# Node scores split 416 to 364 between TensorE and VectorE, and a copy inside DRAM issued from ScalarE's queue

## The chip, the cores and the metric

The kernel runs on one core of a Trainium2 chip. The metric is the time of one execution on the device in microseconds (us). Before the change three runs gave 1009.33, 1010.29 and 1013.35 us, median 1010.29. The core's engines each have their own list of instructions and meet through semaphores: TensorE (PE in the profile, its weight loads PEld), VectorE (DVE), ScalarE (ACT), GpSimd (POOL) and SyncE (SP), which only issues DMAs. ScalarE and GpSimd issue DMAs too.

## The reference

One layer of a graph network with attention, on 100,000 nodes of 64 features and 50,000 edges of 16 features, in float32:

```python
x_t = x @ W2.T
ar = (x * att_r).sum(-1)                     # a score for every node
er = ar[dst]
f_srt = concatenate([x[src], edge_attr]) @ W1.T
el = (f_srt * att_l).sum(-1)                 # a score for every edge
e = leaky_relu(er + el, 0.01)
alpha = exp(e - segment_max(e, dst)[dst]);  alpha = alpha / segment_sum(alpha, dst)[dst]
h = segment_sum(x_t[src] * alpha, dst)
out = layernorm(h + bias) * gamma + beta
return layernorm(x + out)
```

The edges come sorted by destination; a branch that sorts them is there for other inputs and is not entered.

## The kernel before, in words

The nodes lie as 128 partitions of 780 columns (and 160 nodes left over), the edges as 98 partitions of 512. A run has a head, a main loop over blocks of 128 edges, and a tail over tiles of 52 node columns that normalizes and writes the output. The change lies in the head.

The head makes `ar`, the score of each node, in two ways at once. VectorE takes the first `XN * XTILES` columns: for each tile, loaded by SP into one of three buffers `xe`, it multiplies by the row `att_r` (`node_scores`, four multiplications of at most 7 columns) and sums over the features. TensorE takes the other `TX * TXTILES` columns: a tile lies in one of three buffers `xp`; a chunk of 8 columns is transposed into PSUM in four matrix operations (`transposes`), ScalarE copies it to SBUF (`transposed`, L712), and TensorE multiplies it with `att_r` (`node_products`, L884). ScalarE issues the load of the next tile when a tile's last chunk is copied (L417).

At the same time VectorE compacts edges and nodes by bit masks. ScalarE converts each mask to 16 bits (nine for edges, L720, ten for nodes, L748), and between these casts stand fixed numbers of chunk copies, the constants `X_...`. When the node masks are done, the slots of the nodes go to DRAM (`node_slot`). When all node scores are there (L760), they go to DRAM and back (`node_ar`), VectorE shifts them to their places (L1244), they go to DRAM again (`ar_rows`), GpSimd fetches a window of them for each partition (the row window), TensorE sums these into rank order (L933), the result goes to DRAM (`rank_ar`), and GpSimd fetches a window of that for each edge partition (the rank window). VectorE needs it for the edge stage from L1280 on, whose end lets the main loop begin: source scores (L1164), softmax and sums.

GpSimd issues 392 row gathers (L654), one for each edge block, into a ring of 260 columns in `xs`; the ring's free places serve the head as buffers too. Its windows (L608) stand between the gathers at places given by a table, `AT`. A gather also waits, at `EMS`, for the edge masks that lie in the ring from there on and, at `XPS`, for the last product of TensorE's part (`s_xm`), since the `xp` buffers lie there.

SP first issues the loads of the indices, then the weights, then one copy of all edge features inside DRAM, into `attr_rows` (L456), which VectorE reads much later. Then it waits for the flag that tells whether the edges are sorted, and issues the first tiles of node features. The index conversion on VectorE (L1013) waits for seven loads of `dst`; everything else in the head follows it, GpSimd's first gather among it (through `s_srcb`).

Of the kernel before, what the change touches and what calls it, by code (L numbers as in the profile page):

```python
# [5 lines left out]
def gnn_resnorm(nc, x, src, dst, edge_attr, W1, W2, att_l, att_r, bias, gamma, beta, out):  # L6
# [5 lines left out]
    EDGES, DE = edge_attr.shape  # L12
# [23 lines left out]
    assert XP * 4 == EXTRA and XP <= P  # L36
    QN = TN // 4
    QUADS = TW // 4 + 1
    XN, XTILES = 25, 12
    TX, TXTILES = 24, 20  # L40
    XC0 = XN * XTILES
    assert XC0 + TX * TXTILES == TW
    X_ENDS, X_PAIR, X_CAT, X_LAST, X_NODE, X_MASK = 8, 3, 4, 2, 10, 2
    TXC = TX // 8
    NXC = TXC * TXTILES

# [32 lines left out]
    def blocks_in(n):  # L79
        us = [UNITS[u] for u in units_in(n)]  # L80
        return us[0][0], us[0][1], us[-1][2]
# [3 lines left out]
    for r, (k, b0, b1, lo) in enumerate(ROUNDS):  # L85
        n = min(n for n in range(NG) if blocks_in(n)[0] == k and blocks_in(n)[2] > b0)
# [17 lines left out]
    attr_rows = nc.dram_tensor("attr_rows", (EP * EW, DE), f32).ap()  # L104

    ctx = ExitStack()
    with ctx:
# [3 lines left out]
        def sem(name):  # L111
            return ctx.enter_context(nc.semaphore(name))
# [77 lines left out]

        EMS, XPS = 46, 117
        em32 = [flat[0:EP, EMS * E1 + b * EW:EMS * E1 + (b + 1) * EW].bitcast(i32) for b in range(EBITS)]
        xp = [flat[:, XPS * E1 + b * TX * D:XPS * E1 + (b + 1) * TX * D] for b in range(3)]
        XT = XPS * E1 + 3 * TX * D
# [62 lines left out]
        s_attr = sem("s_attr")  # L259
# [122 lines left out]
        def over(row, n, width=D):  # L382
            return row.unsqueeze(1).broadcast_to([row.shape[0], n, width])
# [4 lines left out]
        def cut(n, size):  # L388
            return [slice(a, min(a + size, n)) for a in range(0, n, size)]
# [25 lines left out]
        def x_for_tensor(eng, t):  # L415
            c = XC0 + t * TX
            eng.dma_start(xp[t % 3], x[0:P * TW, :].rearrange("(p n) f -> p n f", p=P)[:, c:c + TX, :].rearrange(  # L417
                "p n f -> p (n f)")).then_inc(s_xp[t % 3], 16)
# [6 lines left out]
        def _(sp):  # L425
# [27 lines left out]
            for h in range(2):  # L453
                with nc.allow_non_contiguous_dma(reason="one number for each partition"):
                    sp.dma_start(att2[h * D:(h + 1) * D, h:h + 1], att_r.unsqueeze(1)).then_inc(s_att, 16)
            sp.dma_start(attr_rows[0:EDGES, :].rearrange("(p n) f -> p (n f)", p=125),  # L456
                         edge_attr.rearrange("(p n) f -> p (n f)", p=125)).then_inc(s_attr, 16)

            with unsorted(sp):
                def halves(to, a):  # L460
# [81 lines left out]
            for n in range(NG):  # L542
                k, b0, b1 = blocks_in(n)
                _, banks, j = gview(n)
                sp.wait_ge(s_u, n + 1)
                sp.dma_start(slot_of[k, HALO:SB, b0:b1, :],
                             rowsu[n % 3][:, 0:banks, 0:j, :].rearrange("p b j f -> p (b j) f")
                             ).then_inc(s_hw[n % 3], 16)
# [19 lines left out]
        def _(pool):  # L568
# [65 lines left out]
                pool.wait_ge(s_rar, 16)  # L634
                window(er0[:, 0:EW + 1], rank_ar[:, :], smi[0:EP, 0:1], s_ewin)

            AT = {32: end_windows, 50: rank_rows, 57: node_windows, 64: halo_windows, 121: ar_windows, 133: edge_windows}
            assert max(AT) < ZONE

            pool.wait_ge(s_srcb, 1)  # L640
            for c, (a, z) in enumerate(CHUNKS):
                for g in range(a, z):
                    if g in AT:
                        AT[g]()
                    if g == EMS:
# [43 lines left out]
        def _(act):  # L689
# [4 lines left out]

            tiny_bias = sc[:, 6:7]

            act.wait_ge(s_ready, 1)
            act.wait_ge(s_src, 16 * 3)
            A.copy(t1[:, 0:EW], srci[:, 0:EW]).then_inc(s_srcf, 1)
# [7 lines left out]
            def transposed(n):  # L707
                for k in range(next_xc[0], next_xc[0] + n):
                    act.wait_ge(s_xtp, k + 1)
                    if k >= 2:  # L710
                        act.wait_ge(s_xm, k - 1)
                    A.copy(xt2[k % 2], psA[:, k % 2, :]).then_inc(s_xt, 1)  # L712
                    if k % TXC == TXC - 1 and k // TXC + 3 < TXTILES:
                        x_for_tensor(act, k // TXC + 3)
                next_xc[0] += n
# [30 lines left out]
            for i, b in enumerate(range(NBITS - 1, -1, -1)):  # L746
                act.wait_ge(s_nm, i + 1)
                A.copy(nmask[b], (nm0, nm1)[i % 2].bitcast(i32)).then_inc(s_nmc, 1)  # L748
                transposed(X_MASK)
            act.wait_ge(s_ns, 1)  # L750
            act.dma_start(node_slot.rearrange("(p n) w -> p (n w)", p=P), nu).then_inc(s_nsw, 16)
            act.wait_ge(s_nsw, 16)
# [233 lines left out]
        def _(dve):  # L986
# [3 lines left out]
            def step(ins):  # L990
                ins.then_inc(s_v, 1)
                count[0] += 1
                dve.wait_ge(s_v, count[0])

            def done(ins, s, value):
                ins.then_inc(s, 1)
                dve.wait_ge(s, value)
# [138 lines left out]
            def node_scores(n):  # L1136
                for b in range(next_x[0], next_x[0] + n):
                    dve.wait_ge(s_xe[b % 3], 16 * (b // 3 + 1))
                    for c in cut(XN, 7):
                        ins = V.tensor_tensor(xe[b % 3][:, c, :], xe[b % 3][:, c, :], over(arow, c.stop - c.start),  # L1140
                                              ALU.mult)
                    step(ins)
                    V.tensor_reduce(arx[:, b * XN:(b + 1) * XN], xe[b % 3], AX, ALU.add).then_inc(s_xeu, 1)
                next_x[0] += n

            node_scores(3)

            dve.wait_ge(s_catc, 1)
            done(V.tensor_scalar(diag[:, 0, 0:EP], ident[0:EP, 0:EP], pairs[:, EW - 1, 0:1], None, ALU.mult), s_last, 1)
            node_scores(1)  # L1150
            dve.wait_ge(s_lastp, 1)
            step(V.tensor_scalar(wide, psT[:, 0, 0:EP], colf[:, 2:3], None, ALU.is_gt))
            step(V.tensor_reduce(sm[:, 4:5], wide, AX, ALU.add))
# [15 lines left out]
                    prod_read[0] = count[0]  # L1169
                next_c[0] += n  # L1170

            node_scores(1)
            dve.wait_ge(s_rwin, 16)
            step(V.tensor_scalar(wider[:, 0:EW], rowwin.rearrange("p (n w) -> p n w", w=2)[:, :, 0], colf[:, 2:3], None,
                                 ALU.is_gt))
# [293 lines left out]
```

## Time and profile before

| | us |
|---|---|
| median of three runs | 1010.29 |
| the profiled execution | 1009.7 |
| its span in the profile | 1008.0 |
| VectorE busy | 761.0 |
| GpSimd busy | 639.5 |
| ScalarE busy | 494.7 |
| TensorE busy (matmul) | 397.6 |

The span runs from the first to the last instruction of the profiled execution; 1.7 us of its time lie around it. Times in the rows below are counted from the span's start. VectorE is the busiest engine over the whole run, but the head, the loop and the tail have different limits, so a share of the whole says little about one of them.

### The profile page before, as it was taken

How to read it: one execution, taken by the hardware profiler on the slowest of the kernel's cores; microseconds unless marked ns; L12 is line 12 of the kernel's file. 1: busy time of each engine (PE TensorE's matmuls, PEld its weight loads, DVE VectorE, ACT ScalarE, POOL GpSimd, SP SyncE). 2: the span in 40 equal slices, each digit the busy share in tenths (PEclk: the TensorE clock that was granted, in tenths of full speed). 3: DMA queues.
4: the chain of work that ended last, by engine and by line, in shares of the span. 5: the costliest groups of instructions: out<-in, count | busy, mean ns of one | idle time of the engine just before them, and what ended most of it. 6: DMA issues, size and time to landing. Idle time of an engine off the chain costs nothing.

```text
span 1008.0 us, 9706 instructions
## 1 busy us (share of the span) xinstructions
PE 397.6 (39%) x2364; PEld 369.0 (37%) x2364; DVE 761.0 (76%) x2127; ACT 494.7 (49%) x1343; POOL 639.5 (63%) x657
## 2 busy tenths in 40 slices
PE   1998898610668666666667750000000000000000
PEld 0987898600568665565557740000000000000000
DVE  7975967299798888998998853056889999999700
ACT  1331332100444444454554432000199999999998
POOL 4777877447777777777777302677777877773000
PEclk9995555555787777777877755555555555555555
DMA  5977339421133222232322210258789999999413
GB/s 190 352 255 250 117 117 299 128 66 31 42 65 72 63 58 65 65 68 60 73 61 65 53 34 10 72 124 202 166 228 271 264 295 273 275 278 265 155 68 137
DMA packets 90303, 144.35 MB, mean 143 GB/s; under 512 B 64410, under 2 KB 65485, under 8 KB 87968
## 3 DMA queue, kind: packets, MB, share of 16 engines
q0 software_dynamic: 27472, 67.51, 27.9%
q1 hardware_dynamic: 59170, 59.84, 18.4%
q10 hardware_dynamic: 3604, 16.38, 4.9%
q8 instruction: 19, 0.31, 0.1%
q14 instruction: 38, 0.31, 0.1%
HBM read 100.85 MB, written 46.03 MB: 146 GB/s over the span
## 4 chain that ended last, share of the span: by engine, by line
DVE 29%; POOL 27%; PE 19%; issue 11%; ACT 9%; DMA 3%; SPq 0%; ACTq 0%; DVEq 0%; POOLq 0%
POOL xs L608 13%; PE psA L952 6%; POOL home L608 6%; DVE yard L1320 5%; POOL xs L654 5%; PE psG L884 5%; PE psG L963 4%; ACT home L849 4%; ACT xs L849 3%; DVE prod L1164 3%; PE psA L896 3%; DVE elb L1167 3%; DVE yard L1341 2%; DVE st L1328 2%; POOL xs L669 2%
## 5 line engine op out<-in xcount | busy, mean ns | idle before, releaser
L654 POOL DMA_INDIRECT xs<-in_x_dram,srcb x392 | 396.5, 1012 | 135.4 <-issue 124.8
L849 ACT ACTIVATE xs<-xs,arx 128x64 f32<-128x64 f32 x520 | 173.3, 426 | 2.1 <-DVE arx L1441 2.1
L608 POOL DMA_INDIRECT xs<-slot_rows,qidx x130 | 124.4, 957 | 44.3 <-issue 39.3
L952 PE MATMUL psA<-yard,xs 128*65 128x128 f32 x784 | 125.8, 320 | 26.7 <-DVE yard L1320 25.7
L952 PEld LDWEIGHTS psA<-yard,xs 128*65 128x65 f32 x784 | 108.4, 165 | 34.7 <-DVE yard L1320 31.5
L963 PE MATMUL psG<-w,yard 65*128 65x129 f32 x784 | 113.4, 300 | 0.0
L884 PEld LDWEIGHTS psG<-att,xs 128*128 128x128 f32 x480 | 106.3, 324 | 9.8 <-ACT xs L712 9.8
L1320 DVE TENSOR_SCALAR yard<-iota,lrb,wb 128x128 f32<-128x128 f32 x392 | 107.4, 360 | 0.5
L963 PEld LDWEIGHTS psG<-w,yard 65*128 65x128 f32 x784 | 107.3, 216 | 1.0
L884 PE MATMUL psG<-att,xs 128*128 128x2 f32 x480 | 100.2, 331 | 8.6 <-ACT xs L712 8.6
L849 ACT ACTIVATE home<-home,arx 128x64 f32<-128x64 f32 (+1 forms) x264 | 88.0, 426 | 0.9 <-DVE arx L1441 0.9
L712 ACT COPY xs<-psA 128x512 f32<-128x512 f32 x60 | 34.9, 587 | 95.4 <-PE psA L896 88.4
L789 ACT COPY yard<-psA 65x384 f32<-65x384 f32 x132 | 61.1, 463 | 34.8 <-PE psG L963 27.4
L608 POOL DMA_INDIRECT home<-slot_rows,qidx x66 | 63.4, 960 | 20.1 <-issue 20.1
L1416 DVE COPY_PREDICATED xs<-psT,xs 128x1664 f32<-128x1664 int32 x10 | 20.0, 2001 | 66.0 <-DMA xs<-slot_rows,qidx 65.9
L896 PE MATMUL psA<-ident,xs 128*128 128x128 f32 x240 | 63.5, 419 | 9.8 <-DMA xs<-in_x_dram 9.8
L1426 DVE BATCH_NORM_STATS2 prod<-xs 128x6 f32<-128x64 f32 x520 | 66.6, 207 | 0.0
L693 ACT ACTIVATE arx<-arx,eps 128x52 f32<-128x52 f32 (+1 forms) x16 | 5.3, 330 | 115.6 <-DVE arx L1433 115.6
L693 ACT ACTIVATE st<-st,sc 128x6 f32<-128x6 f32 (+1 forms) x68 | 20.4, 300 | 81.7 <-DVE st L1328 81.6
L896 PEld LDWEIGHTS psA<-ident,xs 128*128 128x128 f32 x240 | 52.1, 253 | 11.5 <-issue 11.4
L1328 DVE TENSOR_REDUCE st<-yard 128x6 f32<-128x390 f32 (+1 forms) x68 | 36.5, 537 | 25.8 <-ACT yard L800 25.8
L608 POOL DMA_INDIRECT prod<-slot_rows,hidx x12 | 11.4, 952 | 59.5 <-DMA slot_rows<-prod 56.2
(258 smaller groups left out, 776.7 us busy)
## 6 DMA issues: line engine op xcount, KB each, us to landing
xs<-in_x_dram POOLq DMA_DIRECT2D x20, 832.0 KB, 11.1
out_dram<-xs SPq DMA_DIRECT2D x10, 1664.0 KB, 8.8
xs<-in_x_dram ACTq DMA_DIRECT2D x17, 768.0 KB, 4.2
slot_rows<-yard SPq DMA_DIRECT2D x64, 192.0 KB
yard<-in_x_dram SPq DMA_DIRECT2D x12, 800.0 KB, 7.8
home<-in_x_dram POOLq DMA_DIRECT2D x10, 832.0 KB, 12.3
out_dram<-home SPq DMA_DIRECT2D x5, 1664.0 KB, 8.7
xs<-in_x_dram,srcb POOLq DMA_INDIRECT x392, 2.4
```

The source lines that it names most:

```text
L608: gp.indirect_dma_start(to, None, table, bass.IndirectOffsetOnAxis(ap=numbers, axis=0)).then_inc(s, 16)
L654: gp.indirect_dma_start(xs[:, g % RING, 0:D], None, x[:, :], bass.IndirectOffsetOnAxis(ap=srcb[:, g:g + 1], axis=0)).then_inc(s_gs[c % GS] ...
L712: A.copy(xt2[k % 2], psA[:, k % 2, :]).then_inc(s_xt, 1)
L789: A.copy(agg[u % 3][:, 0:(b1 - b0) * BK], psA[0:E1, u % 2, 0:(b1 - b0) * BK]).then_inc(s_agg, 1)
L849: ins = A.activation(wt[i % WR][0:np_, j, :], wt[i % WR][0:np_, j, :], ACT.Identity, bias=fin[i % 2][0:np_, 2, j:j + 1], scale=fin[i % 2][ ...
L884: ins = T.matmul(psG[0][:, 1, c:c + 2], xt2[k % 2][:, j * P:(j + 1) * P], att2[:, :], start=True, stop=True)
L896: ins = T.transpose(psA[:, k % 2, j * P:(j + 1) * P], xp[t % 3][:, a:a + P], ident[:, :])
L952: ins = T.matmul(psA[0:E1, u % 2, j * BK:(j + 1) * BK], xs[:, (k * EP + b0 + j) % RING, :], hotw[u % 4][:, j, :], start=True, stop=True)
L963: ins = T.matmul(psG[n % 2][:, i, j * G:(j + 1) * G], agg[u % 3][:, j * BK:(j + 1) * BK], w65[:, :], start=True, stop=True)
L1320: ins = V.tensor_scalar(hotw[u % 4][:, j, :], iota[:, 0:BK], lrb[:, g:g + 1], wb[:, g:g + 1], ALU.is_equal, ALU.mult)
L1328: V.tensor_reduce(st[n % 2][:, 0, 0:w].rearrange("p (b j) -> p b j", j=j), sqr[n % 2][:, 0:banks, 0:j, :], AX, ALU.add).then_inc(s_var, 1)
L1426: ins = V.bn_stats(b6[:, j, :], y[:, j, :])
```

## The change

The tiles of both parts get other sizes: VectorE 14 tiles of 26 columns, 364, and TensorE 26 tiles of 16 columns, 416 (chunks of 8 columns: 60 before, 52 now). The numbers of chunks between ScalarE's casts and of VectorE's tiles between its waits change with them. In the ring the edge masks move from column 46 to 69 and the `xp` buffers from 117 to 140, and with them the two waits of the gathers. GpSimd's windows move in its table. The copy of the edge features inside DRAM leaves SP's queue and becomes ScalarE's first instruction.

```diff
-    XN, XTILES = 25, 12
-    TX, TXTILES = 24, 20
+    XN, XTILES = 26, 14
+    TX, TXTILES = 16, 26
...
-    X_ENDS, X_PAIR, X_CAT, X_LAST, X_NODE, X_MASK = 8, 3, 4, 2, 10, 2
+    X_ENDS, X_PAIR, X_CAT, X_LAST, X_NODE = 8, 3, 4, 1, 10
...
-        EMS, XPS = 46, 117
+        EMS, XPS = 69, 140
...
-            sp.dma_start(attr_rows[0:EDGES, :].rearrange("(p n) f -> p (n f)", p=125),
-                         edge_attr.rearrange("(p n) f -> p (n f)", p=125)).then_inc(s_attr, 16)
...
-            AT = {32: end_windows, 50: rank_rows, 57: node_windows, 64: halo_windows, 121: ar_windows, 133: edge_windows}
+            AT = {31: end_windows, 46: rank_rows, 54: node_windows, 62: halo_windows, 128: ar_windows, 138: edge_windows}
...
+            act.dma_start(attr_rows[0:EDGES, :].rearrange("(p n) f -> p (n f)", p=125),
+                          edge_attr.rearrange("(p n) f -> p (n f)", p=125)).then_inc(s_attr, 16)
             act.wait_ge(s_ready, 1)
...
                 A.copy(nmask[b], (nm0, nm1)[i % 2].bitcast(i32)).then_inc(s_nmc, 1)
-                transposed(X_MASK)
+                transposed(1 + i % 2)
...
-            node_scores(3)
+            node_scores(4)
 
             dve.wait_ge(s_catc, 1)
             done(V.tensor_scalar(diag[:, 0, 0:EP], ident[0:EP, 0:EP], pairs[:, EW - 1, 0:1], None, ALU.mult), s_last, 1)
-            node_scores(1)
             dve.wait_ge(s_lastp, 1)
...
-            node_scores(1)
+            node_scores(2)
             dve.wait_ge(s_rwin, 16)
```

GpSimd's list from the node window (`xs<-rank_pairs`, 128x1564) over the row window (`xs<-ar_rows`) to the rank window (`ce<-rank_ar`), before. L654 are row gathers, `s_xm` counts the node products of TensorE:

```order
L608 DMA xs<-rank_pairs,smi 128x1564 [waits s_nidx]
L654 DMA xs<-in_x_dram,srcb 128x64 x7
L608 DMA hwin<-rank_pairs,smi 98x6 x4
L654 DMA xs<-in_x_dram,srcb 128x64 x53
L654 DMA xs<-in_x_dram,srcb 128x64 [waits s_xm]
L654 DMA xs<-in_x_dram,srcb 128x64 x3
L608 DMA xs<-ar_rows,smi 128x1536 [waits s_arrow]
L654 DMA xs<-in_x_dram,srcb 128x64 x12
L608 DMA ce<-rank_ar,smi 98x513 [waits s_rar]
```

The same place now (the lines of the file have moved by two):

```order
L606 DMA xs<-rank_pairs,smi 128x1564 [waits s_nidx]
L652 DMA xs<-in_x_dram,srcb 128x64 x8
L606 DMA hwin<-rank_pairs,smi 98x6 x4
L652 DMA xs<-in_x_dram,srcb 128x64 x7
L652 DMA xs<-in_x_dram,srcb 128x64 [waits s_emc,s_ends]
L652 DMA xs<-in_x_dram,srcb 128x64 x58
L606 DMA xs<-ar_rows,smi 128x1536 [waits s_arrow]
L652 DMA xs<-in_x_dram,srcb 128x64 x10
L606 DMA ce<-rank_ar,smi 98x513 [waits s_rar]
L652 DMA xs<-in_x_dram,srcb 128x64 x2
L652 DMA xs<-in_x_dram,srcb 128x64 [waits s_xm]
```

The wait for `s_xm` has moved from ahead of both windows to behind both, and the row window and the rank window stand seven and five gathers later.

ScalarE's list at the first node masks, before: L748 casts a mask, L712 copies transposed chunks, L417 issues a load of a feature tile.

```order
L748 CAST home<-home 128x782
L712 COPY xs<-psA 128x512 x2
L417 DMA xs<-in_x_dram 128x1536
L748 CAST home<-home 128x782
L712 COPY xs<-psA 128x512 x2
L748 CAST home<-home 128x782
```

And now, where the same instructions have the lines L749, L713 and L417:

```order
L749 CAST home<-home 128x782
L713 COPY xs<-psA 128x512
L417 DMA xs<-in_x_dram 128x1024
L749 CAST home<-home 128x782
L713 COPY xs<-psA 128x512 x2
L417 DMA xs<-in_x_dram 128x1024
L749 CAST home<-home 128x782
L713 COPY xs<-psA 128x512
L749 CAST home<-home 128x782
```

Between two casts stand one and two chunk copies in turn, where there were always two.

The start of ScalarE's list, now; before, it began with the table load that waits for the source indices:

```order
L686 UNCONDITIONAL_BRANCH [waits barrier_Pool_Activation_PE_DVE_SP_release]
L696 DMA attr_rows<-in_edge_attr_dram 64x12500
L700 ACT_TABLE_LOAD [waits s_src]
L700 CAST ce<-ce 98x512 [waits s_ready]
L702 CAST srcb<-psT 128x392 [waits s_srct]
```

The copy of 64 pieces of 12,500 words stands ahead of every wait for data.

## Rows read from the trace of the kernel before

**Rows 1.** Page, part 4: the chain that ended last, by engine.

```profile
DVE 29%; POOL 27%; PE 19%; issue 11%; ACT 9%; DMA 3%; SPq 0%; ACTq 0%; DVEq 0%; POOLq 0%
```

**Rows 2.** Timeline of ScalarE: start, duration, what, [idle before it <- releaser].

```profile
104.11 0.84 ACT L748 CAST home<-home 128x782 int16<-128x782 int32 x1 [14.42 <-DVE home L1221]
...
145.64 0.85 ACT L748 CAST home<-home 128x782 int16<-128x782 int32 x1
...
190.16 0.59 ACT L712 COPY xs<-psA 128x512 f32<-128x512 f32 x1 [1.87 <-PE psA L896]
193.36 0.56 ACT L760 COPY arx<-psG 128x480 f32<-128x480 f32 x1 [2.62 <-PE psG L884]
```

**Rows 3.** Timeline of VectorE through the head, same columns.

```profile
4.84 0.43 DVE L1013 CAST ce<-ce 98x514 f32<-98x514 int32 x1 [1.58 <-DMA ce<-in_dst_dram]
...
54.87 2.02 DVE L1140 TENSOR_TENSOR yard<-yard,rows 128x448 f32<-128x448 f32 x4
...
58.66 2.02 DVE L1140 TENSOR_TENSOR yard<-yard,rows 128x448 f32<-128x448 f32 x4
...
146.59 0.57 DVE L1227 TENSOR_SCALAR home<-home 128x782 int32<-128x782 int32 x1 [6.22 <-ACT home L748]
...
200.33 9.49 DVE L1244 COPY_PREDICATED home<-home 128x781 f32<-128x781 int16 x10 [17.55 <-DMA home<-node_ar]
...
235.06 0.46 DVE L1280 TENSOR_SCALAR ce<-iota,ce 98x513 f32<-98x513 f32 x1
...
246.38 1.29 DVE L1164 TENSOR_TENSOR prod<-xs,vrow 128x512 f32<-128x512 f32 x2
```

**Rows 4.** Timeline of GpSimd: gathers (L654) and windows (L608), same columns.

```profile
13.25 1.24 POOL L654 DMA_INDIRECT xs<-in_x_dram,srcb  x1 [9.60 <-issue]
...
140.49 0.94 POOL L654 DMA_INDIRECT xs<-in_x_dram,srcb  x1 [0.30 <-issue]
...
185.67 0.94 POOL L654 DMA_INDIRECT xs<-in_x_dram,srcb  x1 [0.30 <-issue]
193.60 0.94 POOL L654 DMA_INDIRECT xs<-in_x_dram,srcb  x1 [6.99 <-PE psG L884]
...
213.72 1.22 POOL L608 DMA_INDIRECT xs<-ar_rows,smi  x1 [15.43 <-DMA ar_rows<-home]
...
230.92 1.25 POOL L608 DMA_INDIRECT ce<-rank_ar,smi  x1 [0.30 <-issue]
```

**Rows 5.** DMA issues: what, issuing queue, count, KB each, us from issue to landing.

```profile
attr_rows<-in_edge_attr_dram SPq DMA_DIRECT2D x1, 3125.0 KB, 14.3
...
ce<-rank_ar,smi POOLq DMA_INDIRECT x1, 3.5
```

**Rows 6.** Timeline of SP's queue: the first load, and the copy.

```profile
1.54 0.40 SPq L428 DMA_DIRECT2D ce<-in_dst_dram  x1
...
10.03 0.59 SPq L456 DMA_DIRECT2D attr_rows<-in_edge_attr_dram  x1
```

**Rows 7.** A stretch of the copy: busy by engine, PEclk, DMA share, GB/s last.

```profile
14.00:16.00 2.00, 0.00 (x0) 0.00 (x0) 1.93 (x4) 0.00 (x0) 1.69 (x2) 1.00 0.89 375
```

**Rows 8.** Landing of L654's gathers: started in 30 to 47, then in 250 to 300.

```profile
DMA to landing us min/median/max: 3.5/5.1/6.7
...
DMA to landing us min/median/max: 2.3/2.4/3.8
```

**Rows 9.** Waits of VectorE: for what, total us, times, longest.

```profile
DVE prod L1164 <- DMA xs<-in_x_dram,srcb: 1.1, 1, 1.1
```

**Rows 10.** L654 by stretch: length, GpSimd busy (gathers), PEclk, DMA share, GB/s.

```profile
94.00:141.00 47.00, 33.41 (x24) 0.50 0.41 131
141.00:187.00 46.00, 34.95 (x36) 0.50 0.79 236
```

## Prediction, written before the result

> **What bounds the kernel now.** I read the chain that ended last first, then the waits of GpSimd, then the engines' timelines through the head of the program, the stretch up to the first source scores at 246.38 us; the diff touches nothing behind it. The chain has no single owner: VectorE 29%, GpSimd 27%, TensorE 19% [rows 1]. So the worth of an edit has to be read from the stage in which it lies.
>
> In the head, look at three lines that meet. ScalarE empties one transposed chunk of 512 columns every 0.59 + 1.87 = 2.46 us, always waiting for TensorE, and after the last one copies the node scores at 193.36 [rows 2]. They go to DRAM and back, and VectorE, idle for 17.55 us by then, goes on at 200.33 and does not stop until the edge stage at 235.06 and the main loop at 246.38 [rows 3]. GpSimd issues row gathers throughout, and its windows stand at fixed places among them: it idles 6.99 us for the last node products and 15.43 us for the row window's data, 22.4 us in all, the only long waits it has before the tail [rows 4]. The rank window is issued at 230.92 and lands 3.5 us later, at 234.4, just before VectorE comes for it at 235.06 [rows 3, 4, 5]. So GpSimd's line is hidden by 0.6 us: whoever speeds up TensorE and VectorE here meets GpSimd next.
>
> **The change part by part.** *TensorE.* 60 chunks become 52: 8 x 2.46 = 19.7 us less. Between the first and the last of the ten node-mask casts lie 145.64 - 104.11 = 41.5 us with two chunks after each [rows 2]; with one and two in turn the nine intervals cost 1.5 x 2.46 = 3.7 us each, 33 us, so 8.4 us less. VectorE can supply the masks that fast: it waited 6.22 us at the stage's end for ScalarE's casts [rows 3], and that wait goes. Behind the slot write 12 chunks are left instead of 15, another 7.4 us. Together the node scores are complete about 16 us earlier, if the mask stage starts where it did.
>
> *VectorE.* 14 tiles of 26 columns replace 12 of 25. A tile takes 58.66 - 54.87 = 3.79 us [rows 3], so the new one 3.94 and the whole 55.2 - 45.5 = 9.7 us more. It is hidden: VectorE's idle at 146.59 and 200.33 alone makes 23.8 us [rows 3], and seven tiles (27.6 us) after the masks end some 8 us before TensorE's part. One tile goes ahead of the last-pair step and fills a wait there. Without that cover the change would give back the 9.7 us.
>
> *GpSimd's places.* The node-product wait moves from gather 117 to gather 140, behind both windows, and is met there. The row window moves from 121 to 128, the rank window from 133 to 138. Now GpSimd runs through. 36 gathers from 140.49 to 185.67 have a pitch of 45.18 / 35 = 1.29 us, so gather 117 would start at 186.96; eleven more at 1.31 (between the windows 17.20 - 1.52 us hold 12) put the row window at 201.4 instead of 213.72 [rows 4]. With ten gathers between the windows, 17.20 - 2 x 1.31 = 14.6 us later, the rank window is issued at 216.0, lands at 219.5, and VectorE starts the edge stage at 219.6 instead of 235.06: 15.4 us earlier. VectorE itself would be ready there 16 us earlier, so the two lines still nearly meet, with GpSimd the later one once its own start slips (next part).
>
> *The copy.* The 3,125 KB copy inside DRAM leaves SP's queue, where it was issued at 10.03 behind the index loads, and becomes ScalarE's first instruction, which waits for nothing and so goes out at about 1 us, beside SP's first index load at 1.54 [rows 6]. On ScalarE nothing waits behind it but the conversion of the sources, which needs those loads anyway. On SP the first feature tiles move up but stand behind the flag, which is worked out from the same loads; the edge-mask casts, not these tiles, pace the first transposes, so I put nothing on it. The DMA engines moved 375 GB/s while the copy ran in the kernel before [rows 7]: 3.2 MB are 8.5 us. The copy is 64 pieces of 50,000 B, four for each engine at some 2.1 us, while each of SP's loads puts a few small pieces on the same engines. No row shows the index loads beside the copy. From below: 0 us, if small pieces pass. From above: they land only after the copy; it took 14.3 us to land [rows 5], so from 1 us to 15.3 instead of the 4.84 at which VectorE had its indices [rows 3], 10.5 us late. What small transfers met beside saturated engines: gathers landed in 5.1 us against 2.4 [rows 8], 2.7 us each, with the 6 KB rows of feature tiles beside them, not 50 KB pieces. Seven loads that must all land, one after the other in one ring, will need more turns than the copy has pieces, so I take the end of the copy's data, 1 + 1 + 8.5 = 10.5 us, and 0.4 for the last small ones: 10.9 - 4.84 = 6 us. VectorE's first comparison, the sources and GpSimd's first gather at 13.25 [rows 4] all hang on it, so GpSimd's line moves by the whole 6 us, and the rank window, four gathers earlier on a line 6 us late, leaves the mask stage where it was, as assumed above.
>
> The Trainium skill (DMA: Bandwidth & Descriptors, "Issuing engines are not separate DMA queues") says that DMAs of ScalarE, SP and GpSimd run on the same 16 engines and interleave, whoever issued them. It speaks against the hope that another queue takes the copy out of the way, and the slower gathers of rows 8 agree. The same page ("Queues, rings and completion order") has each engine take turns between queues, a packet at a time; by that, if one turn drained all the small pieces of SP's ring, the loads would lose one or two pieces of the copy, 2 to 4 us, which is the first rival below.
>
> *Sum,* against the profiled execution's own 1009.7 us (span 1008.0, 0.6 below the median of 1010.29): 15.4 earlier at the edge stage, less 6.0 for the late indices, makes 9.4. In the main loop VectorE waited 1.1 us for a gather [rows 9]; GpSimd, without its 22.4 us of waits, is further ahead and that goes: 10.5 us. 1009.7 - 10.5 = 999.2, beside the median 999.8. I forecast 1000 us.
>
> **The rivals.** *Small loads pass the copy.* The indices come 2 us late or less; gain 15.4 - 2 + 1.1 = 14.5, 995 us. For it: seven loads landed within 3.3 us of the first issue [rows 3, 6], and gathers beside full queues did land. Against it: every piece of the copy is eight times as long as those beside the gathers.
>
> *The copy holds everything.* The loads come only after its landing, 10.5 us late or a little more; gain 15.4 - 10.5 + 1.1 = 6 down to 2.5 if their own 3.3 us come on top: 1004 to 1007.5, 1006 in the middle. The rebalancing works and the copy spends it. For it: all engines are full while it runs [rows 7].
>
> *Slower: the gathers stretch.* Between 94 and 141, beside VectorE's bit work on the node masks, a gather was busy 33.41 / 24 = 1.39 us, 1.69 with its issue, against 1.29 later [rows 10, 4]. The 57 gathers from 140 us up to the rank window now run beside VectorE at work (more node tiles, the predicated shifts, the edge terms) where GpSimd used to wait. At 1.69 they would cost 57 x 0.4 = 23 us: 1000 + 23 = 1023 us. It decides from a pitch of 1.29 + 10.5 / 57 = 1.48 us. Against it: from 141 to 187, where VectorE ran six node tiles behind its start at 146.59 [rows 3], a gather was busy 34.95 / 36 = 0.97 us [rows 10].
>
> **How the numbers follow.** The forecast with its step sizes has 0.60, small loads passing 0.22, the copy holding everything 0.12, stretched gathers 0.06. About 0.5%, 5 us, is what can be told from no change: faster means under 1005.2 us. The first has 0.95 of its weight there, the second all, the third a third: 0.57 + 0.22 + 0.04 = 0.83. Slower, over 1015.3, has 0.05, and 0.12 is left between. The range goes from 994, where the loads lose under a microsecond, to 1006, the middle of the third case.
>
> **What would show it.** In the new trace VectorE's first index conversion should start near 10.8 instead of 4.84, and GpSimd's first gather near 19 instead of 13.25. GpSimd should have no idle before the row window, which is issued near 207, the rank window near 222, and VectorE should now wait some 6 us for it before the edge stage, near 225.5. The last copy of node scores should stand near 177 and the first source scores near 237. The prediction is wrong in its largest guess if the index conversion starts before 7.5 or after 14; in its mechanism if VectorE meets the rank window without a wait, or if GpSimd's pitch leaves 1.25 to 1.4 us.

## The result, and the profile after

The changed kernel takes 1008.03 us (median of 14 runs, 1005.09 to 1009.9) beside 1010.71 for the kernel before on the same chip (14 runs): a ratio of 0.9963, with a 95% interval of 0.9946 to 0.998. It is faster by some 3 us, which is within the 0.5% that counts as no change. Forecast were 1000 us and a range of 994 to 1006; the prediction was wrong. The profiled execution took 1005.09 us (span 1003.4), the lowest of its runs, so its trace stands 2.9 us below the median, and differences under 3 us in the whole time are not read from it.

The chain that ended last, by engine, in the kernel after:

```profile
POOL 33%; DVE 29%; issue 12%; PE 12%; ACT 9%; DMA 3%; SPq 0%; DVEq 0%; ACTq 0%; POOLq 0%
```

Against [rows 1] TensorE's share fell from 19% to 12% and GpSimd's rose from 27% to 33%. That is the trade that the prediction expected: TensorE's part of the node scores no longer ends last, GpSimd's line does. How late that line is has to be read from the timelines. First VectorE in the kernel after (start, duration, what, idle time before it and its releaser in brackets, as in all timelines below):

```profile
14.15 0.43 DVE L1014 CAST ce<-ce 98x514 f32<-98x514 int32 x1 [10.89 <-DMA ce<-in_dst_dram]
...
145.14 0.57 DVE L1227 TENSOR_SCALAR home<-home 128x782 int32<-128x782 int32 x1
...
190.85 9.54 DVE L1244 COPY_PREDICATED home<-home 128x781 f32<-128x781 int16 x10 [8.29 <-DMA home<-node_ar]
...
232.56 0.49 DVE L1280 TENSOR_SCALAR ce<-iota,ce 98x513 f32<-98x513 f32 x1 [6.75 <-DMA ce<-rank_ar,smi]
...
243.93 1.29 DVE L1164 TENSOR_TENSOR prod<-xs,vrow 128x512 f32<-128x512 f32 x2
```

Beside [rows 3]: the index conversion, the first line, starts at 14.15 instead of 4.84, 9.3 us late. The shifts (L1244) start 9.5 us earlier than before nevertheless, so the rebalancing more than makes up for the late start there; VectorE's wait of 6.22 us at the end of the mask stage (L1227) is gone. But at L1280 VectorE now stands idle for 6.75 us, where it had not waited at all, and starts only 2.5 us earlier than before (232.56 against 235.06). The 2.5 us remain at the first source scores (243.93 against 246.38).

ScalarE in the kernel after, its queue's first line (ACTq) included:

```profile
0.83 0.62 ACTq L696 DMA_DIRECT2D attr_rows<-in_edge_attr_dram  x1
...
110.39 0.84 ACT L749 CAST home<-home 128x782 int16<-128x782 int32 x1 [9.44 <-DVE home L1221]
...
142.12 0.84 ACT L749 CAST home<-home 128x782 int16<-128x782 int32 x1 [1.59 <-DVE home L1221]
...
179.57 0.51 ACT L761 COPY arx<-psG 128x416 f32<-128x416 f32 x1 [2.62 <-PE psG L885]
```

Beside [rows 2]: the ten mask casts start 6.3 us later, take 31.7 us instead of 41.5 between the first and the last, and from the last of them to the last copy of node scores it is 37.5 us instead of 47.7. The node scores are complete 13.8 us earlier although the stage began late. Of these, 4.1 us are lost right behind: from the issue of their write to DRAM to the issue of the read back it takes 7.2 us (180.11 to 187.28), where it took 3.1 (193.95 to 197.03). So the shifts gain 9.5 us and not 13.8.

SP's queue in the kernel after:

```profile
1.55 0.42 SPq L428 DMA_DIRECT2D ce<-in_dst_dram  x1
...
9.11 3.94 SPq L452 DMA_DIRECT2D rows<-in_L_gnn_att_r_dram  x1
```

The first index load is issued as early as before [rows 6]. Some eight microseconds on, the load of `att_r` (one row for every partition, 32 KB) takes SP 3.94 us to issue, where the loads at this place took 0.4 to 0.6, as if its queue were backed up. And here is when the DMA engines got to the small pieces. The table by stretch, kernel after (length, the five engines' busy time, granted clock, DMA share, GB/s):

```profile
2.00:3.00 1.00, 0.00 (x0) 0.00 (x0) 0.55 (x2) 0.00 (x0) 0.84 (x2) 1.00 2.05 700
...
4.00:5.00 1.00, 0.00 (x0) 0.00 (x0) 0.00 (x0) 0.00 (x0) 0.00 (x0) 1.00 1.50 600
...
6.00:7.00 1.00, 0.00 (x0) 0.00 (x0) 0.00 (x0) 0.00 (x0) 0.00 (x0) 1.00 1.69 573
...
9.00:10.00 1.00, 0.00 (x0) 0.00 (x0) 0.00 (x0) 0.00 (x0) 0.00 (x0) 1.00 2.29 670
10.00:11.00 1.00, 0.00 (x0) 0.00 (x0) 0.00 (x0) 0.00 (x0) 0.00 (x0) 1.00 0.18 52
11.00:12.00 1.00, 0.00 (x0) 0.00 (x0) 0.00 (x0) 0.00 (x0) 0.00 (x0) 1.00 0.21 62
12.00:13.00 1.00, 0.00 (x0) 0.00 (x0) 0.00 (x0) 0.00 (x0) 0.00 (x0) 1.00 0.68 182
13.00:14.00 1.00, 0.00 (x0) 0.00 (x0) 0.00 (x0) 0.00 (x0) 0.00 (x0) 1.00 0.48 136
```

The table counts a piece whole in the stretch in which it starts (so a share can be over 1). The four bursts are the copy's four pieces for each engine: they start at about 2, 4, 6 to 8 and 9 to 10 us. The last burst is 670 KB, some 13 pieces, in 2.29 x 16 = 36.6 us of engine time, 2.7 us each, so most of it runs to about 12.5 (an estimate from the table). Next to nothing starts beside it from 10 to 12; from 12 to 14 us the remaining small pieces do (182 and 136 GB/s), and at 14.15 VectorE has its indices. All compute engines are idle from 4 to 14 us. The copy itself landed 12.7 us after its issue, at about 13.5:

```profile
attr_rows<-in_edge_attr_dram ACTq DMA_DIRECT2D x1, 3125.0 KB, 12.7
```

Last GpSimd in the kernel after:

```profile
20.91 1.24 POOL L652 DMA_INDIRECT xs<-in_x_dram,srcb  x1 [17.25 <-ACT srcb L702]
...
63.13 0.97 POOL L606 DMA_INDIRECT xs<-end_rows,smi  x1 [1.82 <-DMA end_rows<-pairs]
...
86.71 1.08 POOL L606 DMA_INDIRECT xs<-rank_pairs,smi  x1 [1.91 <-DMA rank_pairs<-pairs]
...
215.07 0.99 POOL L606 DMA_INDIRECT xs<-ar_rows,smi  x1 [0.30 <-issue]
...
229.28 0.95 POOL L606 DMA_INDIRECT ce<-rank_ar,smi  x1 [0.30 <-issue]
```

Beside [rows 4]: the first gather starts 7.7 us later, at 20.91, two early windows now wait 1.8 and 1.9 us for data that they used to find ready, and the row window, which stood idle for 15.43 us before, comes with none, at 215.07: later than the 213.72 of the kernel before. Only the rank window is earlier, by 1.6 us, since fewer gathers stand between the two.

### The profile page after: what moved, and what is told of

Read it like the earlier page. It is cut to its first block, busy times and chain, and to the rows that moved or that the text cites. A ratio compares the mean times of both kernels' runs of the same rounds, so it can differ in the third digit from the quotient of the medians.

```text
span 1003.4 us, 9522 instructions
## 1 busy us (share of the span) xinstructions
PE 380.4 (38%) x2268; PEld 347.9 (35%) x2268; DVE 770.5 (77%) x2137; ACT 490.1 (49%) x1335; POOL 640.6 (64%) x657
## 3 DMA queue, kind: packets, MB, share of 16 engines
q1 hardware_dynamic: 59378, 57.95, 17.9%
## 4 chain that ended last, share of the span: by engine, by line
POOL 33%; DVE 29%; issue 12%; PE 12%; ACT 9%; DMA 3%; SPq 0%; DVEq 0%; ACTq 0%; POOLq 0%
POOL xs L606 13%; POOL xs L652 10%; POOL home L606 6%; DVE yard L1320 6%; PE psA L953 5%; ACT home L850 4%; PE psG L964 4%; ACT xs L850 3%; DVE prod L1164 3%; DVE elb L1167 3%; DVE yard L1341 3%; DVE st L1328 2%; POOL xs L667 2%; DVE yard L1343 1%; DMA ce<-in_dst_dram 1%
## 5 line engine op out<-in xcount | busy, mean ns | idle before, releaser
L964 PE MATMUL psG<-w,yard 65*128 65x129 f32 x784 | 111.3, 297 | 0.0
L885 PEld LDWEIGHTS psG<-att,xs 128*128 128x128 f32 x416 | 92.8, 327 | 14.3 <-ACT xs L713 14.1
L885 PE MATMUL psG<-att,xs 128*128 128x2 f32 x416 | 88.9, 336 | 11.3 <-ACT xs L713 11.3
L713 ACT COPY xs<-psA 128x512 f32<-128x512 f32 x52 | 30.1, 584 | 54.7 <-PE psA L897 48.9
L897 PE MATMUL psA<-ident,xs 128*128 128x128 f32 x208 | 55.6, 423 | 0.0
L1328 DVE TENSOR_REDUCE st<-yard 128x6 f32<-128x390 f32 (+1 forms) x68 | 36.6, 539 | 23.2 <-ACT yard L801 23.1
L897 PEld LDWEIGHTS psA<-ident,xs 128*128 128x128 f32 x208 | 45.7, 255 | 2.2 <-issue 2.0
```

What stands on the lines that cost most here:

```text
L885: ins = T.matmul(psG[0][:, 1, c:c + 2], xt2[k % 2][:, j * P:(j + 1) * P], att2[:, :], start=True, stop=True)
L897: ins = T.transpose(psA[:, k % 2, j * P:(j + 1) * P], xp[t % 3][:, a:a + P], ident[:, :])
L964: ins = T.matmul(psG[n % 2][:, i, j * G:(j + 1) * G], agg[u % 3][:, j * BK:(j + 1) * BK], w65[:, :], start=True, stop=True)
L1328: V.tensor_reduce(st[n % 2][:, 0, 0:w].rearrange("p (b j) -> p b j", j=j), sqr[n % 2][:, 0:banks, 0:j, :], AX, ALU.add).then_inc(s_var, 1)
```

## The experiments

All ratios are to the kernel before, timed beside each run on the same chip. The first four runs were on one chip and the last two on another, so runs are set against each other by their ratios.

**The copy back on SP's queue.** Everything of the change but the copy:

```diff
+            sp.dma_start(attr_rows[0:EDGES, :]...)      # SP, behind the index and weight loads
-            act.dma_start(attr_rows[0:EDGES, :]...)     # ScalarE, first instruction
```

> The changed kernel with the copy back in SP's queue, behind the index loads. Theory A (the rebalancing is worth what was worked out, and the copy in front of the index loads took it back): VectorE's index conversion starts near 4.9 us instead of 14.15, GpSimd's first gather near 13.3 instead of 20.91, the rank window is issued near 218 instead of 229.28, and the time falls by 8 to 11 us from the changed kernel's 1008 to about 998. Theory B (the rebalancing gains little, because gathers beside VectorE's added work are slower and the places of the windows are late): the index conversion is early again, but the rank window stays within 4 us of 229 and the time within 3 us of 1008.

Measured: 1001.35 us, ratio 0.9897 (0.9878 to 0.9916); profiled execution 999.35. VectorE in this kernel:

```profile
4.85 0.43 DVE L1014 CAST ce<-ce 98x514 f32<-98x514 int32 x1 [1.58 <-DMA ce<-in_dst_dram]
...
180.84 9.55 DVE L1244 COPY_PREDICATED home<-home 128x781 f32<-128x781 int16 x10 [8.07 <-DMA home<-node_ar]
...
223.81 0.49 DVE L1280 TENSOR_SCALAR ce<-iota,ce 98x513 f32<-98x513 f32 x1 [7.97 <-DMA ce<-rank_ar,smi]
...
235.18 1.29 DVE L1164 TENSOR_TENSOR prod<-xs,vrow 128x512 f32<-128x512 f32 x2
```

Its last copy of node scores on ScalarE:

```profile
170.35 0.51 ACT L761 COPY arx<-psG 128x416 f32<-128x416 f32 x1 [2.62 <-PE psG L885]
```

The index conversion is where it was before the change, to 0.01 us. L1280 is 11.25 us earlier than before and the first source scores 11.2 us; the time follows with 10.4 (by the ratio). So the rebalancing alone, with its moved windows, is worth some 10.4 us, and moving the copy costs 0.9963 - 0.9897 = 0.0066 of the time, 6.7 us. Yet 11.25 us is not the 15.4 that were worked out for L1280 without the copy. GpSimd in this kernel tells why:

```profile
52.27 0.94 POOL L654 DMA_INDIRECT xs<-in_x_dram,srcb  x1 [0.30 <-issue]
...
54.41 2.44 POOL L608 DMA_INDIRECT xs<-end_rows,smi  x1 [1.20 <-DMA end_rows<-pairs]
...
141.20 1.30 POOL L654 DMA_INDIRECT xs<-in_x_dram,srcb  x1 [0.30 <-issue]
...
188.30 1.60 POOL L654 DMA_INDIRECT xs<-in_x_dram,srcb  x1 [0.30 <-issue]
190.21 0.98 POOL L654 DMA_INDIRECT xs<-in_x_dram,srcb  x1 [0.30 <-issue]
...
206.37 1.02 POOL L608 DMA_INDIRECT xs<-ar_rows,smi  x1 [0.30 <-issue]
...
220.54 0.95 POOL L608 DMA_INDIRECT ce<-rank_ar,smi  x1 [0.30 <-issue]
```

The first and the third of these gathers, the 31st and the 81st of the run, in the kernel before:

```profile
53.44 0.94 POOL L654 DMA_INDIRECT xs<-in_x_dram,srcb  x1 [0.30 <-issue]
...
138.47 1.71 POOL L654 DMA_INDIRECT xs<-in_x_dram,srcb  x1 [0.31 <-issue]
```

The 31st gather is 1.2 us earlier than before, the 81st is 2.7 us later, with the same windows behind it in both. So 3.9 us are lost ahead of 141 us, in a stretch where I had left GpSimd's line as it was. The end window now waits 1.20 us for data, 0.9 more than the usual issue; the windows of the stretch are busy 0.9 us longer, 0.65 of it the end window (2.44 us instead of 1.79); the other 2.1 us are the 50 gathers, 60.8 us busy instead of 58.7. The 117th gather (190.21; the prediction and the table `AT` count from 0) is 4.5 us later than before (185.67 in [rows 4]), so another 1.8 us are lost between the 81st and the 117th, and the row window comes 5.0 us behind the 201.4 that was worked out. These 1.8 us lie where VectorE makes the shifts (L1244, 180.84 to 190.4): three gathers there, at 183.16, 186.39 and 188.30, are busy 1.60 to 1.68 us, their neighbours 0.94. In the kernel before the shifts ran from 200.33, and GpSimd stood waiting through them [rows 3, 4]. The other traces of the new kernel show the same: gathers of over 1.5 us in this part of the list lie beside the shifts. By stretch, GpSimd's gathers in this kernel:

```profile
140.00:187.00 47.00, 36.33 (x36) 0.50 0.72 227
187.00:206.00 19.00, 15.04 (x14) 0.50 0.19 44
```

That is 1.01 us busy for one and 1.07 in the last stretch, 1.31 and 1.37 with the 0.30 us of issue, against the 0.97 of [rows 10] and the pitch of 1.29: a little stretched on the average, nowhere near the 1.48 from which the slower rival decided.

**The copy alone.** The kernel before, with nothing changed but the copy's queue:

```diff
-            sp.dma_start(attr_rows[0:EDGES, :]...)      # SP, behind the index and weight loads
+            act.dma_start(attr_rows[0:EDGES, :]...)     # ScalarE, ahead of its wait for s_ready
```

> The kernel before with the copy alone moved to the head of ScalarE's queue. Theory A: the indices come 9.3 us late, the first gather 7.7 us, and since before the change TensorE, VectorE and GpSimd all follow them, the main loop starts 7 to 9 us later: about 1018 us against 1010.7. Theory B (the late indices are absorbed by waits further on, such as the transposes that started late for want of features): no change, 1009 to 1013 us.

Measured: 1021.27 us, ratio 1.009 (1.0074 to 1.0106), 9.1 us slower by the ratio. VectorE, then GpSimd, in this kernel:

```profile
15.11 0.43 DVE L1013 CAST ce<-ce 98x514 f32<-98x514 int32 x1 [11.85 <-DMA ce<-in_dst_dram]
```

```profile
223.21 0.94 POOL L606 DMA_INDIRECT xs<-ar_rows,smi  x1 [15.93 <-DMA ar_rows<-home]
...
240.07 1.24 POOL L606 DMA_INDIRECT ce<-rank_ar,smi  x1 [0.30 <-issue]
```

The conversion is 10.3 us late, the row window 9.5 and the rank window 9.2 us [rows 3, 4], and the idle time ahead of the row window (15.93 against 15.43) did not absorb any of it. That wait is for the node scores, whose whole chain starts at the indices: the delay moves the waiting and the waited-for together. Only a wait for something that does not hang on the indices could have hidden it, and the time, 9.1 us longer, shows that none hid much.

**The copy late on ScalarE's queue.** The change whole, but the copy issued behind the third node-mask cast, at 108 us:

```diff
-            act.dma_start(attr_rows[0:EDGES, :]...)     # ScalarE, first instruction
...
+                if i == 2:                              # behind the cast of the third node mask
+                    act.dma_start(attr_rows[0:EDGES, :]...)
```

> The changed kernel with the copy still on ScalarE's queue but issued behind the third cast of a node mask, near 110 us, when the DMA engines are about half idle; its data are first read by SP's load near 160. Theory A: like the copy on SP, 997 to 999 us, since the index loads are alone again. Theory C (it is not the place in time but the queue that matters: two HW queues at once cost): the feature tiles and windows beside the late copy are held as the index loads were, the node scores come 5 us or more later than in the copy-on-SP run, and 3 us or more of its gain are lost.

Measured: 1001.87 us, ratio 0.99 (0.9882 to 0.9919), the same as with the copy on SP. So it is not ScalarE's queue that costs, it is the moment: both later places behind the index loads give the 6.7 us back, within the intervals. VectorE, then ScalarE's queue, in this kernel:

```profile
221.80 0.49 DVE L1281 TENSOR_SCALAR ce<-iota,ce 98x513 f32<-98x513 f32 x1 [1.76 <-DMA ce<-rank_ar,smi]
```

```profile
195.73 0.33 ACTq L773 DMA_DIRECT2D ar_rows<-home  x1
```

VectorE comes to L1281 2.0 us earlier than in the first experiment, with 1.76 us of waiting instead of 7.97, since its own line is later here: the shifted node scores go out at 195.73 instead of 191.49, as their first way to DRAM and back took 10.2 us instead of 6.6. The two lines nearly meet. That the whole time is no better (1001.87 against 1001.35) is inside the two intervals.

**The copy at the front in small pieces.** The change whole, the copy's 64 pieces of 50,000 B cut into 2,000 of 1,600 B:

```diff
-            act.dma_start(attr_rows[0:EDGES, :].rearrange("(p n) f -> p (n f)", p=125),
-                          edge_attr.rearrange("(p n) f -> p (n f)", p=125)).then_inc(s_attr, 16)
+            act.dma_start(attr_rows[0:EDGES, :].rearrange("(a b c) f -> b a (c f)", b=16, c=25),
+                          edge_attr.rearrange("(a b c) f -> b a (c f)", b=16, c=25)).then_inc(s_attr, 16)
```

> The changed kernel with the copy at the head of ScalarE's queue as in the changed kernel, but in 2,000 pieces of 1,600 bytes instead of 64 of 50,000, 125 for each engine. Theory A1 (the engines take turns between the queues piece by piece, so a load waits for one piece of the copy at each turn): with pieces 30 times smaller the index conversion starts at 6 to 8 us instead of 14.15, and the time is 1000 to 1003 us. Theory A2 (the loads wait for the copy's bytes, however they are cut): it starts at 12 us or later and the time stays at 1006 to 1010 us.

Measured: 1005.41 us, ratio 0.9928 (0.9911 to 0.9945). Four views of this kernel: VectorE, ScalarE, GpSimd, and the copy among the DMA issues (its last figure: us from issue to landing).

```profile
10.11 0.43 DVE L1014 CAST ce<-ce 98x514 f32<-98x514 int32 x1 [6.84 <-DMA ce<-in_dst_dram]
```

```profile
16.08 0.48 ACT L702 CAST srcb<-psT 128x392 int32<-128x392 f32 x1 [1.01 <-PE psT L868]
```

```profile
20.87 1.64 POOL L652 DMA_INDIRECT xs<-in_x_dram,srcb  x1 [17.22 <-issue]
```

```profile
attr_rows<-in_edge_attr_dram ACTq DMA_DIRECT2D x1, 3125.0 KB, 18.4
```

The conversion starts at 10.11: 4.0 us earlier than with the big pieces and still 5.3 us later than without the copy, between the two answers that this run was made to tell apart. The copy took longer to land (18.4 us against 12.7), so the small loads were done some 9 us ahead of its end, where with big pieces they waited for nearly all of it. So 4.0 of the 9.3 us go with the size of a piece. The other 5.3 would be the sharing of the engines; that is argued, as no run takes it apart. GpSimd got nothing from it: its first gather starts at 20.87, as in the kernel after, 4.3 us behind the end of the conversion that it waits for (16.08 + 0.48). What held it there is not settled; the timeline says "issue" only. A candidate, not shown: two pieces of 8,192 B of the queue that loads instructions start at 18.83 and 19.89 here, the first of them with the copy's last pieces, and in all eight traces the first gather comes 2.0 to 2.4 us behind the first of these two (13.25 behind 11.15 in the kernel before). The head ends as late as in the kernel after (first source scores at 244.26 against 243.93), and the gain in the median (0.9928 against 0.9963, intervals just touching) is not explained by anything that I found.

**GpSimd's windows eight gathers earlier.** Two runs. If GpSimd's places end last, taking gathers from ahead of the windows must bring the edge stage forward until VectorE's own line is met. The same edit on the kernel with the copy on SP and on the changed kernel:

```diff
-            AT = {31: end_windows, ..., 62: halo_windows, 128: ar_windows, 138: edge_windows}
+            AT = {31: end_windows, ..., 62: halo_windows, 120: ar_windows, 130: edge_windows}
```

> The copy-on-SP kernel (e1) with the row window at gather 120 instead of 128 and the rank window at 130 instead of 138; nothing else. In e1 the row window's data were sent at 191.49 and GpSimd reached its place only at 206.37; VectorE then waited 7.97 us for the rank window. Theory A (GpSimd's fixed places end last): the row window goes out near 196, the rank window near 210 and lands near 213.5, VectorE's own work (done at 215.8 in e1) becomes the later one, and the time falls 7 to 8 us from e1's 1001.35 (0.9897 of before) to about 994, 0.982 of before. Theory B (what GpSimd gains in the head is taken back by the main loop, since gathers then stand behind): less than 3 us.

Measured with the copy on SP: 994.08 us, ratio 0.9823 (0.9802 to 0.9843). VectorE, then GpSimd:

```profile
216.60 0.46 DVE L1280 TENSOR_SCALAR ce<-iota,ce 98x513 f32<-98x513 f32 x1
```

```profile
196.05 0.94 POOL L608 DMA_INDIRECT xs<-ar_rows,smi  x1 [0.30 <-issue]
...
209.92 1.00 POOL L608 DMA_INDIRECT ce<-rank_ar,smi  x1 [0.30 <-DMA rank_ar<-ce]
```

L1280 starts 7.2 us earlier than in the first experiment, without a wait, and the time falls by 7.3 us (7.5 by the ratios). So GpSimd's places did end last there, by about the 7.97 us that VectorE had been waiting. Little went back in the main loop: VectorE waits there for a gather once, 2.35 us, which it did not in the first experiment. The rank window now comes just as its data lands ("DMA rank_ar<-ce" ends its 0.30 us), so an earlier place would only wait. This version is faster than both kernels of the case.

> The changed kernel, copy still at the head of ScalarE's queue, with the row window at gather 120 and the rank window at 130. Data for the row window were sent at 201.49 there, GpSimd reached the place at 215.07, VectorE waited 6.75 us for the rank window. Theory A: the row window goes out near 205, the rank window near 219, VectorE goes on near 226 instead of 232.56, 6 to 7 us less, about 1001.5 us or 0.990 of before. Theory B (the late indices, not the places, are all that holds the changed kernel): less than 2 us, 1006 to 1008.

Measured with the copy at ScalarE's head: 1005.02 us, ratio 0.9937 (0.9914 to 0.996). VectorE in this kernel:

```profile
14.71 0.43 DVE L1014 CAST ce<-ce 98x514 f32<-98x514 int32 x1 [11.45 <-DMA ce<-in_dst_dram]
...
227.71 0.46 DVE L1280 TENSOR_SCALAR ce<-iota,ce 98x513 f32<-98x513 f32 x1
...
239.03 1.29 DVE L1164 TENSOR_TENSOR prod<-xs,vrow 128x512 f32<-128x512 f32 x2
```

Its wait ahead of L1280 is gone as expected, and L1280 starts 4.85 us earlier than in the kernel after. The time fell by 0.0026, 2.6 us, with intervals that overlap. VectorE's own line was later in this execution (14.71 against 14.15 at its start). The traces show where the 4.85 us went: the first source scores come 4.9 us earlier than in the kernel after (239.03 against 243.93), the last ones only 1.0 us (570.50 against 571.50), and what follows them takes 2.5 us longer. One wait for a gather, 0.54 us, is part of that. The rest is open: this profiled execution took 1006.63 us, above its median, and that of the kernel after 1005.09, below its own, so the two traces cannot settle it. Between this run and the one on SP, the copy costs 0.9937 - 0.9823 = 0.0114, 11.5 us (11.1 at L1280), once nothing of it is hidden behind GpSimd.

## Why the prediction was wrong, step by step

- **What comes last.** The order held: TensorE's part and VectorE came forward and met GpSimd's line, and moving the windows alone gave 7.3 us on the kernel without the early copy. That VectorE waited 6.75 us, where some 6 were said, is luck. The prediction's 6 us were to come from the copy, which was to hold GpSimd's line and leave the mask stage where it was; but the mask casts came 6.3 us late as well. Without the copy the prediction had VectorE ready 16 us earlier, at 219.1, and going on at 219.6, so that the lines nearly met; measured with the copy on SP, it waited 7.97 us. GpSimd's line was late by itself, and the copy then held both.
- **TensorE's part.** The direction held, the size was low. The mask stage shortened by 9.8 us (8.4 worked out), the part behind it by 10.3 (7.4). With the copy on SP the mask stage also began 2.8 us earlier than before (101.32), and the last copy of node scores, at 170.35, was 23.0 us earlier rather than 16. What was over bought nothing, since GpSimd's line was later. The pace of the stage passed to VectorE: the last cast had no wait before and now waits 1.59 us for VectorE's mask.
- **VectorE's 9.7 us more.** Hidden, as said: it still had to wait for the rank window.
- **GpSimd's places.** The term was mis-sized. The sum put L1280 15.4 us earlier without the copy; measured with the copy on SP it was 11.25, so 4.15 us were lost. The step that failed is the one that left the line up to gather 117 as it was and stretched only what stood behind it: 3.9 us went between the 31st and the 81st gather, to a wait of the end window, longer windows and longer gathers, and 1.8 us between the 81st and the 117th, to gathers that now run beside VectorE's shifts. Of these 5.7 us the 31st gather had made up 1.2 by coming earlier.
- **The copy at the front.** The other mis-sized term, and the one that the prediction called its largest guess. It took 6.0 us; the indices came 9.3 us late, past the 14 us that it had named as its refutation. What failed is "the end of the copy's data, and 0.4 for the last small ones". The data did not end at 10.5, which was worked out from the 375 GB/s of two microseconds [rows 7]; from 2 to 13 us the engines moved 319 GB/s, the loads included. The last burst ran to about 12.5, the copy landed at about 13.5, and the small pieces followed it for another two microseconds, not 0.4. From the copy on SP to the copy at the front L1280 moved by 8.75 us, 2.75 more than assumed.
- **The sum.** At L1280 9.4 us were forecast and 2.5 came: 4.15 lost at GpSimd's places and 2.75 at the copy make the missing 6.9.
- **The main loop's 1.1 us** can't be told from the time. The wait itself is gone in the kernel after and with the copy on SP. But from the first source scores to the end of the span it took 761.6 us before, 759.4 in the kernel after, 762.4 with the copy on SP and 765.9 with the copy in front and early windows, and these differences of several us are not explained.
- **The rivals.** "The copy holds everything" gave 1004 to 1007.5 us and comes nearest: at the indices its picture, loads landing with the end of the copy, is what the trace shows. But its sum met the time by two errors that cancel: it had the copy cost 10.5 us, while in this kernel it cost 6.7 to 8.75, and the rebalancing gain 16.5, while it gained 10.4 to 11.25. "Small loads pass" is refuted by the 9.3 us, and with pieces thirty times smaller the loads still came 5.3 us late. "The gathers stretch" is refuted in its size by the pitch of 1.31 to 1.37 us, but not in kind: the predicated shifts that it named did lengthen the gathers beside them, and of the 5.7 us that GpSimd lost between the 31st and the 117th gather 3.9 are longer gathers.
- **The chances.** The copy's bounds, 0 and 10.5 us, held the truth. The middle was taken by working out one end time to a tenth of a microsecond and giving it 0.60; the reason against small loads passing (each piece is long) spoke as much for the upper bound, which got 0.12. Also the places' term had no range of its own, though a stretch of 0.1 us in 57 gathers is 5.7 us.

The Trainium skill (DMA: Bandwidth & Descriptors, "Queues, rings and completion order") has each DMA engine take turns between queues, a packet at a time. In kind the traces agree: with the same bytes in pieces of 1,600 B the indices came at 10.11 instead of 14.15. The 2 to 4 us that the prediction worked out beside its sum do not come out of the traces, as the delay was 9.3 us; they stood on its own condition that one turn drains all of SP's small pieces.

## What to carry to other kernels

A large copy that nothing reads soon must not be issued ahead of the loads on which everything starts, on another engine's queue either: here that cost 6.7 us on the new kernel and 9.1 on the old, and at neither of two later places did it cost that. If one line gets shorter, look at what stands at a fixed place on the other engines and move it along; the same rebalancing gave 10.4 us with the windows at gathers 128 and 138, and 17.9 us (by the ratio 0.9823) at 120 and 130. When one engine's wait goes, look at what its neighbour did in that time: GpSimd used to stand still during VectorE's shifts, and its gathers now run beside them and take longer. When a term's bounds are 0 and 10 us and no row shows the case, the forecast is the range; here the upper bound, the end of the copy, came nearer than the middle.

## What the runs showed of the hardware

- A delay of 9.3 us for the seven loads of the destination indices, one of 192 KB and six of 2 KB or less: issued 0.7 us behind a copy of 3,125 KB inside DRAM in 50,000 B pieces, on another queue, they landed about with that copy's end (VectorE started at 14.15 instead of 4.84). In 1,600 B pieces the copy needed 18.4 us instead of 12.7 and the loads came at 10.11.
- Issuing took longer beside the copy: one load of 32 KB took SP 3.94 us to issue, and 0.59 in the kernel before.
- Gathers of GpSimd beside VectorE's predicated shifts (L1244) took up to 1.68 us instead of 0.94 (copy on SP).
- In the run with small pieces GpSimd's first gather came 4.3 us after its data was there, with "issue" as the only reason given; what held it is not shown.
